# Attention layer with top-128 keys: row sums placed between the next pair's scores, one score block placed earlier, fewer small vector steps

## What was changed

The row sums leave `attend`. They become a function of their own, called block by block after the score tiles of step K+1 (nine blocks over the first score tiles after the first one); their order is unchanged, and the signal `pv_full` now follows the last of them. The first score tile of K+1 is issued inside `attend(K-2)`, at its seventh key block (n = 6), behind the flag of K-1. On VectorE the table of slopes is stored with the other sign, so that a negation in `next_step` goes; `sides` writes its product to where `choose` copied it before; and the two sums in `choose` are made by one reduction of twice the size behind two multiplications that no longer wait for each other.

```diff
-            def scores(K):
+            def scores(K, part, summed=False):
...
+                if part == 0:
+                    one(*columns(K)[0])
+                    return
+                rest = columns(K)[1:]
+                last = len(rest) - (0 if 0 in units(K) else 1)
+                sums = blocks(K - 3) if summed else []
+                for x, c in enumerate(rest):
+                    one(*c)
+                    for n in range(len(sums) * x // last, len(sums) * min(x + 1, last) // last):
+                        row_sums(K - 3, n)
+                if 0 in units(K):
+                    smallest()
...
-                    if kt == i:
-                        for m in range(n - i, n + 1):
-                            for h in range(HG):
-                                ins = pe.matmul(a_PVSM[HD * h:HD * h + HD, j, 1, :], ones[:, 0:HD], a_PT[:, m, h * P:h * P + P],
-                                                start=(m == n - i), stop=(m == n))
-                ins.then_inc(a["pv_full"], 1)
+
+            def row_sums(K, n):
+                j, i, kt = blocks(K)[n]
+                for h in range(HG):
+                    ins = pe.matmul(a_PVSM[HD * h:HD * h + HD, j, 1, :], ones[:, 0:HD], a_PT[:, n, h * P:h * P + P],
+                                    start=(kt == 0), stop=(kt == i))
+                if n == len(blocks(K)) - 1:
+                    ins.then_inc(a["pv_full"], 1)
...
                         if n == 1 and K0 <= K - 1 < K1:
                             flag(K - 1)
+                        if n == 1 and K + 1 < K1:
+                            if (K + 1) % 4 == 0:
+                                stacked((K + 1) // 4)
+                            scores(K + 1, 0)
...
-                        scores(K + 1)
+                        scores(K + 1, 1, summed=K - 2 >= K0)
                         maxima(K + 1)
...
-                dve.tensor_tensor(t[:, 1, 0:w], t[:, 0, 0:w], s, ALU.add).then_inc(a["t_new"], 1)
+                dve.tensor_tensor(t[:, 1, 0:w], t[:, 0, 0:w], s, ALU.subtract).then_inc(a["t_new"], 1)
...
-                step(dve.tensor_scalar(per, a_slope[:, K % 2, 0:w], -1.0, None, ALU.mult))
-                step(dve.copy_predicated(span, same.bitcast(I32), per))
+                step(dve.copy_predicated(span, same.bitcast(I32), a_slope[:, K % 2, 0:w]))
...
-                step(dve.tensor_tensor(a_tau[:, K % 2, 0:w], t, sigma, ALU.mult))
+                step(dve.tensor_tensor(a_L[:, 0:w, 0], t, sigma, ALU.mult))
...
-                ch.mark(dve.tensor_copy(L[:, :, 0], a_tau[:, K % 2, 0:w]))
...
-                step(dve.tensor_tensor(PR, OH, L[:, :, 0:8], ALU.mult))
-                step(dve.tensor_reduce(low, PR, mybir.AxisListType.X, ALU.add))
-                step(dve.tensor_tensor(PR, OH, L[:, :, 1:9], ALU.mult))
-                step(dve.tensor_reduce(high, PR, mybir.AxisListType.X, ALU.add))
+                ch.mark(dve.tensor_tensor(a_PR[:, 0:w, :], OH, L[:, :, 0:8], ALU.mult))
+                step(dve.tensor_tensor(a_PR[:, 8:8 + w, :], OH, L[:, :, 1:9], ALU.mult))
+                step(dve.tensor_reduce(a_low_high[:, :, 0:w], a_PR.rearrange("p (s x) j -> p s x j", s=2)[:, :, 0:w, :],
+                                       mybir.AxisListType.X, ALU.add))
```

More of the change, by code:

```diff
@@ L52 @@
 A_BUNDLES = [(7, 0), (6, 1), (5, 2), (4, 3)]
-A_ARENA = 35584
+A_ARENA = 35712
 QK_ROPE = {"half": [(d + 16) % 32 for d in range(32)], "pairs": [d ^ 1 for d in range(32)]}
@@ L169, in build @@
         a_VX = a_take(SEQ // 4)
-        a_small = a_take(768)
+        a_small = a_take(896)
         at = [0]
@@ L193, in build @@
         a_L = tiny(8, 9)
-        a_neg, a_tau = tiny(2, 8), tiny(2, 8)
+        a_neg = tiny(2, 8)
         a_OH = tiny(8, 8)
-        a_PR = tiny(8, 8)
-        a_low, a_high, a_good = tiny(8), tiny(8), tiny(8)
+        a_PR = tiny(16, 8)
+        a_low_high, a_good = tiny(2, 8), tiny(8)
+        a_low, a_high = a_low_high[:, 0, :], a_low_high[:, 1, :]
         ended_well = tiny(2)
@@ L390, in stacked, with one @@
                 pe.wait_ge(a["low_k"], 4 * (it + 1))
-            def scores(K):
+            def scores(K, part, summed=False):
                 par = K // 4 % 2
                 keys = a_KS[0:3 * HD, par, :]
-                for j, i, h in columns(K):
+                def one(j, i, h):
                     key, n = ("s", K, j, h), (i + 1) * P
@@ L402, in scores, with smallest @@
                     pe.matmul(dst[:, n - P:n], ident16[:, :], future16[:, :], start=False, stop=True).then_inc(a["s_full"], 1)
-                if 0 in units(K):
+                def smallest():
                     key = ("max", K)
@@ L482, in aatt_tensor @@
                 stacked(b * NG)
-                scores(K0)
+                scores(K0, 0)
+                scores(K0, 1)
                 maxima(K0)
@@ L501, in aatt_tensor @@
                     if K + 1 < K1:
-                        if (K + 1) % 4 == 0:
-                            stacked((K + 1) // 4)
-                        scores(K + 1)
+                        scores(K + 1, 1, summed=K - 2 >= K0)
                         maxima(K + 1)
+                    elif K - 2 >= K0:
+                        for n in range(9):
+                            row_sums(K - 2, n)
                 pe.wait_ge(a["s_free"], AT_S["flag", K1 - 1] + 1)
@@ L736, in nearest @@
                     where, n = span_of(K, j, h)
-                    ch.mark(dve.scalar_tensor_tensor(out=a_D[:, where], in0=a_D[:, where], scalar=a_tau[:, K % 2, x:x + 1],
+                    ch.mark(dve.scalar_tensor_tensor(out=a_D[:, where], in0=a_D[:, where], scalar=a_L[:, x, 0:1],
                                                      in1=a_D[:, where], op0=ALU.is_ge, op1=ALU.subtract, reverse1=True))
@@ L744, in choose @@
                 w = len(columns(K))
-                L, OH, PR = a_L[:, 0:w, :], a_OH[:, 0:w, :], a_PR[:, 0:w, :]
+                L, OH = a_L[:, 0:w, :], a_OH[:, 0:w, :]
                 low, high = a_low[:, 0:w], a_high[:, 0:w]
-                ch.mark(dve.tensor_copy(L[:, :, 0], a_tau[:, K % 2, 0:w]))
                 step(dve.tensor_tensor(OH, a_neg[:, K % 2, 0:w].unsqueeze(2).to_broadcast([P, w, 8]),
                                        neg_iota.unsqueeze(1).to_broadcast([P, w, 8]), ALU.is_equal))
-                step(dve.tensor_tensor(PR, OH, L[:, :, 0:8], ALU.mult))
-                step(dve.tensor_reduce(low, PR, mybir.AxisListType.X, ALU.add))
-                step(dve.tensor_tensor(PR, OH, L[:, :, 1:9], ALU.mult))
-                step(dve.tensor_reduce(high, PR, mybir.AxisListType.X, ALU.add))
+                ch.mark(dve.tensor_tensor(a_PR[:, 0:w, :], OH, L[:, :, 0:8], ALU.mult))
+                step(dve.tensor_tensor(a_PR[:, 8:8 + w, :], OH, L[:, :, 1:9], ALU.mult))
+                step(dve.tensor_reduce(a_low_high[:, :, 0:w], a_PR.rearrange("p (s x) j -> p s x j", s=2)[:, :, 0:w, :],
+                                       mybir.AxisListType.X, ALU.add))
                 dve.tensor_tensor(a_good[:, 0:w], low, high, ALU.is_gt).then_inc(a["good"], 1)
@@ L1948, in tables @@
             search[:, n, 0, HG * j:HG * j + HG] = z[:, i:i + 1]
-            search[:, n, 1, HG * j:HG * j + HG] = slope[:, i:i + 1]
+            search[:, n, 1, HG * j:HG * j + HG] = -slope[:, i:i + 1]
             search[:, n, 2, HG * j:HG * j + HG] = (i + 1) * P / 2 - AIM
```

## The computation

```python
draft = einsum('bhqd,bhkd->bhqk', qr, kr) + causal_future
_, draft_indices = top_k(draft, 128)               # num_remain = 128
mask = full(neg); mask[draft_indices] = 0.0; mask = where(causal_future, neg, mask)
scores = einsum('bhqd,bhkd->bhqk', qr, kr) / sqrt(HD) + mask
attn = softmax(scores)
out = einsum('bhqk,bhkd->bhqd', attn, v) @ Wo.T
```

## Where the time went without the edit

| what | value |
|---|---|
| time, median of 3 runs (lowest to highest) | 6612.69 us (6607.02 to 6613.08) |
| profiled execution: its own time, its span | 6620.98 us, 6618.9 us |
| steps of the first batch, 112 to 1770 us: busy PE, DVE, ACT | 882.04, 1339.77, 871.74 us of 1658 us |
| steps of the second batch, 2000 to 3640 us: busy PE, DVE, ACT | 970.85, 1269.92, 922.57 us of 1640 us |
| granted TensorE clock in these two stretches | 0.64 and 0.66 of full speed |

### One profiled run, no edit

How to read it: one execution, slowest core, us unless ns; L and a number is a source line. 1 busy time by engine, 2 the same in 40 slices (tenths; PEclk the granted TensorE clock), 3 DMA queues, 4 the chain that set the end, 5 groups by cost and what they waited for, 6 DMA issues and landing times. The chain is left out here.

```text
span 6618.9 us, 78391 instructions
## 1 busy us (share of the span) xinstructions
PE 4642.3 (70%) x29040; PEld 2644.6 (40%) x29040; DVE 4099.8 (62%) x9403; ACT 2506.5 (38%) x5615; POOL 970.9 (15%) x713
## 2 busy tenths in 40 slices
PE   5514566655585555666556869679998989998698
PEld 2302333333343333333333435356554455563354
DVE  5898778787825878778877221466665266663212
ACT  3514565555613555565556110113333023332000
POOL 1101111011001111101110000053342134430000
PEclk7655677666687666676666889779998989999899
DMA  1000000000021000000000220200001200002301
GB/s 50 3 0 8 8 8 3 9 8 3 30 76 43 3 8 8 8 3 9 8 3 29 73 90 0 86 24 21 26 21 67 81 23 22 25 16 86 106 0 51
DMA packets 120563, 190.43 MB, mean 29 GB/s; under 512 B 28594, under 2 KB 78386, under 8 KB 120180
## 3 DMA queue, kind: packets, MB, share of 16 engines
q1 hardware_dynamic: 120180, 185.50, 8.3%
HBM read 135.13 MB, written 50.33 MB: 28 GB/s over the span
## 5 line engine op out<-in xcount | busy, mean ns | idle before, releaser
L567 ACT ACTIVATE junk<-a_arena 128x1024 bf16<-128x1024 f32 (+6 forms) x1792 | 1457.6, 816 | 468.8 <-DVE a_arena L697 412.5
L437 PE MATMUL bank<-QS,KS 97*128 97x512 f32 x576 | 399.6, 694 | 1032.7 <-ACT a_arena L575 855.4
L437 PEld LDWEIGHTS bank<-QS,KS 97*128 97x128 f32 x576 | 148.5, 258 | 1186.6 <-ACT a_arena L575 716.9
L1421 DVE TENSOR_REDUCE b_arena<-bank 128x1 f32<-128x512 f32 (+3 forms) x768 | 408.1, 555 | 319.8 <-PE bank L1112 182.7
L1308 ACT ACTIVATE b_arena<-bank 128x512 f32<-128x512 f32 (+3 forms) x768 | 339.6, 491 | 514.1 <-PE bank L1140 267.0
L891 POOL TENSOR_TENSOR a_arena<-a_arena,halves 128x4 f32<-128x4 f32 (+1 forms) x64 | 96.4, 1506 | 2811.7 <-DVE a_arena L672 2811.7
L1659 PE MATMUL bank<-arena 128*128 128x512 f32 x1024 | 488.1, 599 | 25.2 <-ACT arena L1723 25.2
L654 DVE TENSOR_SCALAR_CACHE_REDUCE a_arena<-bank 128x1024 f32<-128x1024 f32 (+6 forms) x448 | 351.3, 822 | 246.7 <-PE bank L402 243.8
L1501 POOL CAST QK_B<-b_arena 32x1024 fp32r<-32x1024 f32 x256 | 418.2, 1633 | 558.6 <-DVE b_arena L1404 523.9
L401 PE MATMUL bank<-KS,QS 96*128 96x512 f32 (+2 forms) x704 | 275.4, 467 | 293.7 <-DVE a_arena L654 249.5
L575 ACT ACTIVATE a_arena<-bank 128x512 f32<-128x512 f32 x576 | 321.4, 591 | 290.2 <-PE bank L442 274.8
(11 more groups left out here) (240 smaller groups left out, 9035.8 us busy)
## 6 DMA issues: line engine op xcount, KB each, us to landing
b_arena<-in_b_w SPq DMA_DIRECT2D x48, 512.0 KB, 3.5
a_arena<-n_L_attn_a_hidden_states SPq DMA_DIRECT2D x32, 512.0 KB, 3.5
arena<-x SPq DMA_DIRECT2D x32, 512.0 KB, 13.4
b_arena<-x SPq DMA_DIRECT2D x32, 512.0 KB, 4.4
a_arena<-in_a_wq SPq DMA_DIRECT2D x16, 512.0 KB, 3.7
ot<-a_arena SPq DMA_DIRECT2D x128, 64.0 KB, 1.7
a_arena<-in_a_wo SPq DMA_DIRECT2D x16, 512.0 KB, 6.9
a_arena<-ot SPq DMA_DIRECT2D x16, 512.0 KB, 7.3
```

Of the source, the lines that this page charges most:

```text
L437: pe.matmul(dst.rearrange("p (h n) -> p h n", h=HG), a_KS[0:97, par, kt * P:kt * P + P], a_QS[0:97, par, :, i * P:i * P + P], start=True, ...
L567: act.activation(a_junk[:, m % 2, 0:n], a_S[:, K % 2, where], ACT.Sign, bias=a_t[:, K % 2, k, x:x + 1], scale=-1.0, accum_out=a_acc[:, K % ...
L1421: dve.tensor_reduce(mxp[:, p, x:x + 1], S_bank[:, n % 2, 0:w], mybir.AxisListType.X, ALU.max).then_inc(q["s_free"], 1)
```

## Expected

The prediction took VectorE to set the pace, busy about 80%. About 70 us from scores made ahead and 35 us from small VectorE savings gave 105 us less: 6508 us, range 6425 to 6595.

## Timing with the edit

The kernel needs nearly the same time, 0.40% more.

The kernel became slower. Its median is 6640.34 us (8 runs, 6622.15 to 6644.04) beside 6612.66 us for the kernel before on the same chip (8 runs, 6607.02 to 6613.43): a ratio of 1.0040, 95% interval 1.0031 to 1.0049. The profiled execution took 6641.65 us, with a span of 6639.6 us.

What follows compares the result with a forecast made beforehand.

Steps and rivals of the forecast that it cites:

- VectorE sets the pace: Where the change acts, VectorE is busy about 80%; its wait for TensorE's scores, 243.8 us, is what the change touches.
- With one score tile ready: At the hand-over VectorE starts at once instead of idling 4.75 us; about 0.7 us of flag handling stays.
- the small steps: VectorE's negation with its wait, twice a step, and work in choosing are saved: 0.6 us a step, 35 us.
- The gap between a score's matmuls and its copy-out: Between scores, it hides only some of roughly 0.6 us of row sums; net gain 1.1 us a step, about 70 us.
- The steps before 896-wide scores: VectorE's idle time before these copies-out leaves little to win: 12.2 us over seven, 1.7 us each.
- the wait for counts: VectorE's wait for ScalarE's counts, 306.2 us before, shouldn't grow much.
- The strongest way to the other side: TensorE's clock falls as its row-sum run is split: 1.5 us lost a step, about 6670 us; slower 0.14 in all.

## Looking back

### Why the prediction was wrong

The forecast was 6508 us, 105 us less; the kernel took 28 us more. The main cause is TensorE's clock. The row sums of a pair used to come in dense runs of matmuls, the last of them right ahead of the next pair's scores; in two such stretches the granted clock was on its way up, at a mean of 0.60 and 0.54, and it was 1.00 for the scores behind them. The change cut the runs into pieces and put them between score tiles (a score tile is one head's scores in PSUM, which VectorE copies out). In one execution of each kernel 312 of 424 score tiles ran at the lower level, 1.2 GHz, where 123 had before. At that level TensorE needs longer for a tile and the row sums behind it than VectorE for copying a tile out, so VectorE waits tile by tile. Two things show it. Within one execution of the changed kernel the copying out for one kind of pair, (4,3), took 13.3 us in the 13 steps whose tiles were all low and 9.0 to 9.5 us in the three with one or two low tiles, with the same instructions. (The lower level alone does not do it: two hand-overs with all tiles low but no row sums between them took 8.3 and 8.4 us, where others to the same pair with all tiles low took 13.0 us.) And there is a kernel that makes all row sums twice, once in the old run and once between the tiles: 52 low tiles, and a ratio to the kernel before of 0.9916 instead of the change's 1.0040.

The Trainium skill, "TensorE: Matmul & The Clock Gate", section "Part 1: The HAM clock gate", says: "the default state is throttled, and activity releases the throttle". The traces agree for the dense run: 0.60, then 1.00. They do not for row sums between score tiles: one such stretch, in which TensorE is shown busy for 11.30 of 11.30 us, stayed at 0.50, and the measurement decides.

Point by point:

- *VectorE sets the pace and the wait for scores (243.8 us) is what the change touches.* Right. It is the hand-overs from one pair to the next (the stretches in which VectorE copies the next pair's scores out) that changed most, from 753 to 827 us in 60 steps.
- *With one score tile ready VectorE can start at once; about 0.7 us of flag handling stays.* Right: it started after 0.8 us. The early tile got no size of its own, only a common term with the row sums between the tiles: with it and the small steps, row sums in their old runs, the kernel took 6547.06 us, a ratio of 0.9874, and the hand-overs were 84 us, 1.4 us a step, shorter than with the small steps alone. It won least in the kind of hand-over that the forecast was worked out on, to the pair (4,3): there 10.8 became 10.5 us, since the wait moved to the second tile.
- *The gap between a score's matmuls and its copy-out hides part of 0.6 us of row sums after each score, which leaves a net gain of 1.1 us a step, 70 us.* This is the step that failed. It took the durations of a hand-over that followed a run of row sums, so those of the upper clock level, 0.56 us for a 640-wide tile, as if splitting the run left the level alone. In 13 of the 16 changed hand-overs to (4,3) the same tile takes 0.90 us and the row sums behind it 0.66 or 1.08 us, so VectorE (0.82 us a tile) waits at nearly every one. A hand-over to the pair (4,3) then takes 13.3 us; where the clock was up it took 9.0 to 9.5 us, 1.2 to 1.7 us less than the 10.7 us before. The forecast was about right for those three steps. Instead of a gain of 70 us the hand-overs lost 73.
- *The steps before 896-wide scores have little to win, 1.7 us each.* (The 12.2 us behind this are of 28 copies in seven hand-overs.) They lost most with the change, from a median of 8.4 to 12.7 us. Whether they had little to win is not settled: with the row sums left in their runs the early tile brought these hand-overs to 7.4 us, from 8.4 us in the kernel before, but from 10.1 us with the small steps alone, which is more than any other pair won.
- *The small steps bring 0.6 us a step, 35 us.* The term was three times too large. With them alone the kernel took 6629.34 us against 6628.73. VectorE's work did fall by 43 us, but its wait for ScalarE's counts grew by 47 us (306.2 to 353.4), so that 0.2 us a step came off; projections at the lower level (9.58 us for what also took 7.10) took most of even that back. In the changed kernel the wait for counts stayed at 314.1 us, as forecast.
- *The strongest way to the other side: the clock falls because the run is split, 1.5 us lost a step, about 6670 us.* That is what happened. It was the main way of being slower, which had a chance of 0.14 in all, and its price was close to the truth (hand-overs 1.2 us longer a step; 6640 us in place of 6670). The rows had spoken for it: the two stretches had a mean clock of 0.64 and 0.66, so both levels were in use, and in the hand-over that the forecast was worked out on the trace shows the rise within the row sums.

The time outside the hand-overs shrank by 46 us, which the forecast had not foreseen beyond its small steps; 36 us of it are in the 14 steps behind the pair (7,0), and about half of these are clock too: before, eight of twelve projections there took 9.4 to 9.6 us instead of 7.1 us, after, two.

What stays open: why part of the hand-overs of the changed kernel have the upper level and others, of the same instructions, the lower. No run tried that by itself.

### What to carry to other kernels

Where TensorE changes between two clock levels, a dense run of matmuls ahead of a critical stretch can do two jobs, its own and, as here, that of raising the clock; before breaking it up, price the stretch at the lower level's durations too, from rows of the same trace. Moving only the first tile of the critical stretch ahead of the run, with the small VectorE steps, kept the run and gave 1.3%. A test by doubling is cheap: if making the suspect work twice, once in the old place, is faster than making it once, its own time was not the cost.

### What the runs showed of the hardware that was not expected

The lower level can last through a stretch in which TensorE is shown busy almost without a break: 11.30 of 11.30 us in one woven hand-over of the changed kernel, 12.14 of 12.80 us in one of the kernel with four extra matmuls in TensorE's wait, both at 0.50. The Trainium skill, "TensorE: Matmul & The Clock Gate", section "HAM oscillation — how this bites in real kernels", puts falls to the lower level down to idle gaps; the fall to the first of these levels came ahead of the stretch, and what gap led to it was not followed, but in the stretch itself the rows show none, and the level did not rise. With four 512-wide matmuls added in the wait ahead of such stretches 269 of 424 score tiles were low instead of 312, with the run of row sums added 52 (single traces, on different chips).

The changed kernel's hand-overs to the pair (4,3) fell into two groups with nothing between, three of 9.0 to 9.5 us and 13 of 13.3 us, within one execution; with the four extra matmuls they were eight and eight. So a mean over steps says little here; count the steps in each group.
